# A fused RWKV-6 attention and FP4 feed-forward layer: TensorE's loop written out, and four steps moved between and along the queues of VectorE, GpSimd and ScalarE

### Which function is being tuned?

```
attention:  dx = shift(xn) - xn;   lora = tanh((xn + dx*miu_x) @ A)
            for each of five streams f in W, K, V, R, G:  xx_f = xn + dx * (lambda_f + lora_f @ B_f)
            k, v, r = xx_k @ Wk', xx_v @ Wv', xx_r @ Wr';  g = silu(xx_g @ Wg')
            w = td_miu + tanh(xx_w @ td_A) @ td_B;  decay = exp(-exp(w))
            per head, in time:  y_t = r_t @ (S + u*k_t v_t');   S = decay_t * S + k_t v_t'
            yn = group norm of y;   attention = (yn * g) @ Wo'
ffn:        q() rounds blocks of 16 to an FP4 grid with one scale a block
            h = silu(q(xn) @ q(Wgate)') * (q(xn) @ q(Wup)');   ffn = q(h) @ q(Wdown)'
```

### What was edited?

- PE's loop over steps 2 to 6 is written out, five copies of the body one behind the other; the other engines' loops stay.
- The addition of x to stream W is made in two instructions of half the width, by channel halves. The first waits only for DVE's first half (`s_wmix`) and has a semaphore of its own (`s_wxx`); PE's two products of that half wait for this alone.
- POOL's addition of G goes in front of `scale_hidden` of unit 6.
- The first key rescaling goes from POOL to DVE, behind its first query rescaling; the branches for n = 0 in POOL's function go.
- On DVE `head_stats` goes in front of `ffn_product` of unit 3; on POOL `head_rstd` in front of `rescale_keys(6)`; on ACT `head_xn` in front of `hidden_abs(2)` and of `hidden(0)`, and these two change places.

```diff
 TensorE
-                pe.wait_ge(s_mix, before(step, 5) + 1)
-                pe.wait_ge(s_xx, before(step, 5) + 1)
+                pe.wait_ge(s_wxx, through(step))
                 for k in range(HALVES):
+                    if k:
+                        pe.wait_ge(s_mix, before(step, 5) + 1)
+                        pe.wait_ge(s_xx, before(step, 5) + 1)
...
-            with pe.Fori(2, CHUNKS - 1) as step:
+            for step in range(2, CHUNKS - 1):
 ScalarE, levels
-                hidden(step, 0)
-                hidden_abs(step, 2)
                 if more:
                     head_xn(step + 1)
+                hidden_abs(step, 2)
+                hidden(step, 0)
                 hidden_abs(step, 3)
 VectorE, stream
-                    if h == 0:
+                    if h == 0 and f == W_MIX:
+                        ins.then_inc(s_wmix, 1)
+                    elif h == 0:
 VectorE, levels
                 rescale_queries(step, 0)
+                lone = dt[:, DT_AT[1]:DT_AT[1] + HBS * L].rearrange("p (n two) -> p n two", two=2)[:, :, 1]
+                k = kk[:].rearrange("p b (n two) -> p (b n) two", two=2)[:, :, 0]
+                v.tensor_tensor(k, k, lone, ALU.mult).then_inc(s_kup, 1)
...
                 ffn_round(step, 1)
+                if more:
+                    head_stats(step + 1)
                 ffn_product(step, 3)
                 rescale_queries(step, 5)
-                if more:
-                    head_stats(step + 1)
 GpSimd
+            def add_x_decay(step):
+                pool.wait_ge(s_wmix, through(step))
+                x3 = xx[:, W_MIX].rearrange("p h (b t) -> p (h b) t", b=B)
+                pool.tensor_tensor(x3[:, 0:B], x3[:, 0:B], xnt0[:, 0:B], ALU.add).then_inc(s_wxx, 1)
+                pool.wait_ge(s_mix, before(step, 5) + 1)
+                pool.tensor_tensor(x3[:, B:], x3[:, B:], xnt0[:, B:], ALU.add).then_inc(s_xx, 1)
...
-                add_x(step, W_MIX, 0)
+                add_x_decay(step)
...
-                if tail:
-                    scale_hidden(prev, 6)
                 add_x(step, G_MIX, 4)
...
                 if tail:
+                    scale_hidden(prev, 6)
                     scale_hidden(prev, 7)
...
-                rescale_keys(step, 0)
                 rescale_keys(step, 1)
...
                 rescale_keys(step, 5)
-                rescale_keys(step, 6)
                 if more:
                     head_rstd(step + 1)
+                rescale_keys(step, 6)
```

More of the change, by code:

```diff
@@ L215, in build @@
         s_z, s_xqn, s_att, s_hm, s_hqn, s_fo, s_wq = sem("s_z"), sem("s_xqn"), sem("s_att"), sem("s_hm"), sem("s_hqn"), sem("s_fo"), sem("s_wq")
+        s_wmix, s_wxx = sem("s_wmix"), sem("s_wxx")
         s_pinit, s_dx, s_xx, s_rk, s_kup, s_vb = sem("s_pinit"), sem("s_dx"), sem("s_xx"), sem("s_rk"), sem("s_kup"), sem("s_vb")
@@ L1296, in rescale_keys @@
                 pool.wait_ge(s_lev, before(step, 7) + n + 1)
-                if n:
-                    pool.wait_ge(s_kup, before(step, 7) + n)
+                pool.wait_ge(s_kup, before(step, 7) + n)
                 over = dt[:, DT_AT[m]:DT_AT[m] + HBS * L // m].rearrange("p (n two) -> p n two", two=2)[:, :, 1]
                 k = kk[:].rearrange("p b (n two m) -> p (b n) two m", two=2, m=m)[:, :, 0, :]
[L1301 to L1304, removed]
+                pool.tensor_tensor(k, k, bcast(over, m), ALU.mult).then_inc(s_kup, 1)
             def y_centre(step):
```

### What did one profiled run look like?

The page is one execution under the profiler, slowest core; times in us unless marked ns, Lnnn a source line. Parts: engine busy times, 40 slices in busy tenths (PEclk is TensorE's granted clock), DMA queues, the critical chain, the costliest instruction groups (busy, mean ns, idle before and its releaser), DMA issues.

```text
span 806.2 us, 17350 instructions
## 1 busy us (share of the span) xinstructions
PE 683.1 (85%) x6873; PEld 498.3 (62%) x6873; DVE 621.4 (77%) x1085; ACT 288.1 (36%) x500; POOL 358.5 (44%) x245
## 2 busy tenths in 40 slices
PE   0486879989989979999799897998699998998986
PEld 0143765657756767568657576476575677575765
DVE  1899868888777866788587885878757887888783
ACT  2032152533534143532425334252433425253312
POOL 2455545335443434535353352624534354533550
PEclk9888999999999989999899998999989999999999
DMA  7001000000000000000000000000000000000000
GB/s 225 16 0 27 2 2 2 0 28 28 2 1 26 2 29 1 1 27 2 29 0 1 28 26 5 0 8 22 28 2 1 26 2 28 1 1 2 28 2 26
DMA packets 13994, 13.85 MB, mean 17 GB/s; under 512 B 1888, under 2 KB 13664, under 8 KB 13920
## 3 DMA queue, kind: packets, MB, share of 16 engines
q1 hardware_dynamic: 13920, 12.73, 4.9%
HBM read 8.53 MB, written 4.19 MB: 16 GB/s over the span
## 4 chain that ended last, share of the span: by engine, by line
PE 38%; DVE 24%; issue 21%; POOL 10%; ACT 4%; SPq 2%; DMA 1%; POOLq 0%; DVEq 0%; ACTq 0%
PE gu L347 6%; PE ft L372 5%; PE pair L333 3%; PE pair L545 3%; PE pair L439 3%; POOL kk L1302 3%; POOL xx L1273 3%; DVE xx L986 3%; PE pair L322 3%; PE pair L409 2%; DVE hv L902 2%; PE pair L456 2%; POOL kk L1304 2%; PE pair L459 2%; PE ft L365 2%
## 5 line engine op out<-in xcount | busy, mean ns | idle before, releaser
L1282 POOL TENSOR_TENSOR raw<-hv,hsc 128x352 f32<-128x352 f32 x64 | 50.4, 788 | 140.3 <-DVE hv L904 140.3
L1273 POOL TENSOR_TENSOR xx<-xx,xnt 128x1024 f32<-128x1024 f32 x40 | 86.6, 2173 | 51.2 <-DVE xx L986 51.2
L333 PE MATMUL pair<-xx,wproj 128*128 128x512 f32 x192 | 98.6, 661 | 10.0 <-POOL xx L1273 10.0
L372 PE MATMUL ft<-wdn,raw 128*128 128x256 f32 (+1 forms) x384 | 96.1, 392 | 3.5 <-ACT raw L727 3.5
L347 PE MATMUL gu<-wgu_hi,xqt_hi 128*128 128x352 f32 x256 | 88.8, 347 | 8.7 <-DVE hv L1000 8.7
L1302 POOL TENSOR_TENSOR kk<-kk,dt 128x512 f32<-128x512 f32 x48 | 65.9, 1373 | 65.2 <-PE pair L409 48.1
L706 ACT ACTIVATE sg<-gu 128x352 f32<-128x352 f32 x64 | 29.7, 465 | 152.3 <-PE gu L347 152.3
L372 PEld LDWEIGHTS ft<-wdn,raw 128*128 128x128 f32 (+1 forms) x384 | 68.3, 189 | 25.6 <-issue 14.0
L347 PE MATMUL gu<-wgu_hi,xqt_lo 128*128 128x352 f32 x256 | 82.5, 322 | 0.0
L347 PE MATMUL gu<-wgu_lo,xqt_hi 128*128 128x352 f32 x256 | 82.5, 322 | 0.0
L409 PE MATMUL pair<-rr,kk 64*64 64x64 f32 (+1 forms) x2880 | 68.8, 228 | 13.5 <-POOL kk L1304 8.6
(11 more groups left out here) (143 smaller groups left out, 1356.3 us busy)
## 6 DMA issues: line engine op xcount, KB each, us to landing
xl<-in_x SPq DMA_DIRECT2D x8, 512.0 KB, 3.8
out<-raw SPq DMA_DIRECT2D x8, 512.0 KB, 3.5
raw<-in_w_gu SPq DMA_DIRECT2D x1, 1408.0 KB, 9.5
wproj<-in_w_proj SPq DMA_DIRECT2D x1, 1280.0 KB, 6.3
raw<-in_w_dn SPq DMA_DIRECT2D x1, 704.0 KB, 10.1
wblora<-in_b_lora SPq DMA_DIRECT2D x8, 32.0 KB, 1.8
walora<-in_w_lora SPq DMA_DIRECT2D x1, 160.0 KB, 2.9
wtdb<-in_td_b SPq DMA_DIRECT2D x2, 64.0 KB, 2.2
```

The lines of the kernel that those rows point to most:

```text
L333: mm = pe.matmul(to[:, h * N:(h + 1) * N], wproj[:, w, k, h * P:(h + 1) * P], xx[:, f, k, :], start=(k == 0), stop=(k == HALVES - 1))
L372: mm = pe.matmul(dn, hxt[0:w, t, :], wdn[0:w, t, :], start=(t == 0), stop=(t == KT - 1))
L1273: pool.tensor_tensor(x3, x3, xnt0, ALU.add).then_inc(s_xx, 1)
L1282: pool.tensor_tensor(blocked(to), hidden_blocks(u), bcast(hsc[:, u % 2, 0, :], BLOCK), ALU.mult).then_inc(s_hx, 1)
```

### What were the times without the change?

| | before |
|---|---|
| median of 3 runs | 810.2 us (806.6 to 817.72) |
| the profiled execution | 807.94 us, of which the span is 806.2 us |
| busy PE, DVE, POOL, ACT | 85%, 77%, 44%, 36% of the span |
| chain that ended last, by engine | PE 38%, DVE 24%, issue 21%, POOL 10%, ACT 4% |
| mean granted clock of PE | 0.958 of full |

### What was expected?

PE was taken to bound the kernel, by its waits at loop edges and for other engines. Gains of 22.3 + 11.2 + 4.2 + 7.0 + 0 = 44.7 us gave 765 us, range 755 to 788.

### Did it help?

Faster: a run takes 4.1% less time than it did.

The median fell from 810.1 us to 777.7 us (776.1 to 779.7, four executions each): ratio 0.959, 95% interval 0.952 to 0.966. It lies inside the range, but 12.2 us above the 765.5 us of the sum against the median. The profiled execution took 776.1 us (span 774.3), 31.8 us less than that of before, where the sum had 44.7.

A forecast was written before the change was run, and what follows sets the result against it.

The forecast's parts named there:

- the sum: Whole kernel: gains of 22.3 + 11.2 + 4.2 + 7.0 + 0 = 44.7 us, giving 765.5 us against the median.
- What bounds the kernel: PE, busy for 85% of the span, leads the chain that ended last; DVE follows with 77%.
- The loop: PE's four back edges: written out, each saves 5.58 us net, 22.3 us in all; low end 11.7.
- The row statistics: PE's wait for normalised rows goes whole: 1.87 us at six passages, 11.2 us.
- Stream W: Halved addition of x brings K's product 0.6 us earlier in steps 1 to 7: 4.2 us.
- Stream G: POOL's addition in front of unit 6's scaling ends PE's 1.08 us wait: 1.0 a step, 7.0 us.
- The first key rescaling: On DVE, level 1 starts 0.65 us earlier, but DVE's later product holds PE up: taken as nothing.
- the forecast: The terms' middles and most of their ends hold: 755 to 778 us, chance 70%.
- the first rival: DVE becomes the bound, held out by POOL's additions; only the loop's gain stays: 776 to 794 us, 18%.
- The second and third: PE's written-out code: stalls as before at each passage, 797 us, 8%; or starves for code, 878 us, 4%.

### Why was the prediction right, and where it was not?

**What bounds the kernel** was read rightly: PE, by waits at named places, of which the loop's edges were the largest.

**The loop.** Seven steps of 90.2 us are 631.4 us against 653.6 before: 22.2 us, the term was 22.3. That the whole step gave the size, and not the idle alone (11.7), was right, and the reason that was given, that PE works slower for a while behind the stall, is in the trace of before. Two stretches behind the second back edge, and one further on, by windows (columns as above):

```profile
390.95:397.78 6.83, 4.57 (x49) 4.43 (x48) 1.05 (x2) 1.28 (x3) 0.58 (x1) 0.50 0.01 2
397.78:421.67 23.89, 22.17 (x172) 15.44 (x170) 17.48 (x44) 8.37 (x18) 12.40 (x7) 1.00 0.00 1
421.67:425.08 3.41, 3.41 (x6) 1.51 (x5) 3.38 (x6) 0.50 (x1) 2.39 (x3) 0.50 0.00 0
```

The lower clock stands there for 6.83 us with the stall and for 3.41 us in the mixing. The loop is what costs, since the same code written out has no issue wait. By what means it stalls PE is in part visible: the DMA records of the kernel before have one 16 KB piece of code fetched at each of the eight stalls. At the first stall of an edge the fetch begins 0.15 to 0.31 us after PE fell idle, and at all eight PE goes on 1.4 to 1.8 us after the piece has landed; at the written-out passage a piece is fetched at 202.0 us while PE works on. So a fetch goes with each stall, which speaks for code that the jump makes the engine wait for; no run has the jump without the fetch, and that the fetch is the cause is not shown. The Trainium skill's 51 and 108 ns (Advanced Engine Details and Errata, Control Flow Timing) are no price for an edge of this loop: the run that differs in this line alone gained 20.5 us, 5.1 us for each of four edges.

**The row statistics.** 89.65 - 87.88 = 1.77 us a step, the term was 1.87. The cover that was argued for the later product and query rescaling on DVE held: level 6 waits for one once, in step 0 (2.3 us, where it had waited 1.9 us for POOL before), and in no later step. By seven steps that is 12.4 us, where the term had 11.2 for six.

**Stream W.** 88.37 - 87.88 = 0.49 us a step, 3.4 us in place of 4.2. The half additions take 1.20 and 1.19 us, not the estimated 1.11; L513 waits 0.58 us, where the prediction wanted at most 0.5; and PE waits for K as well:

```profile
310.31 1.20 POOL L1281 TENSOR_TENSOR xx<-xx,xnt 128x512 f32<-128x512 f32 x1 [3.12 <-DVE xx L989]
...
311.45 1.19 POOL L1283 TENSOR_TENSOR xx<-xx,xnt 128x512 f32<-128x512 f32 x1
...
312.59 2.19 POOL L1288 TENSOR_TENSOR xx<-xx,xnt 128x1024 f32<-128x1024 f32 x1
...
312.79 0.65 PE L513 MATMUL pair<-xx,wtda 128*64 128x256 f32 x4 [0.58 <-POOL xx L1283]
```

**Stream G: the step that failed.** "PE is ready at 169.31 - 1.08 = 168.23" took PE's readiness from before as given. PE has the transposes of the feed-forward's input in front of G's product, and these wait for DVE's product of unit 7, which stands behind the rounding that the earlier addition holds out. The term of 7.0 us measured -0.05 us a step, nothing. The text even said that DVE's rounding could be first to go or last, and that the two exclude each other; it priced that for POOL alone and asked of DVE only who reads the scaling. The question that it didn't ask of each operation that can be held out is: what is queued behind it, and does PE wait for that? The kernel with unit 7's product first got the 1.0 us that had been summed and 0.4 more; what the 0.4 come from is not shown.

What the trace shows here agrees with the Trainium skill (SBUF — State Buffer, Who interferes with whom), by which a DVE instruction with two SBUF inputs contends with a GpSimd instruction that reads SBUF: L907 and POOL's addition have two SBUF inputs each, and DVE's, the later to start, ends 0.38 us after POOL's, 2.38 us in place of 0.53. In the kernel with unit 7's product first L1005, with one input in PSUM, took 0.51 us although POOL's addition began in the middle of it, and that addition took 2.17 us.

**The first key rescaling**: 0.1 us a step, 0.7 in all, taken as nothing. Right, and by the working given: what it gains at level 1 comes out, nearly all of it, at DVE's products.

**The sum again.** 22.2 + 12.4 + 3.4 + 0 + 0.7 = 38.7 us if all seven steps were 87.88; in fact 38.4 (653.6 - 615.2). The span has 31.9. Of the 6.5 us between, 3.2 are the two longer steps, at the lower clock. Another 1.6 are the end, from the last recurrence on, by windows of before and after:

```profile
764.70:806.10 41.40, 30.82 (x234) 25.63 (x234) 25.57 (x62) 8.77 (x20) 11.74 (x9) 1.00 0.04 15
```
```profile
731.20:774.30 43.10, 32.50 (x234) 26.78 (x234) 25.54 (x62) 9.38 (x20) 11.72 (x9) 0.96 0.04 14
```

PE has the same 234 products and is busy 1.68 us longer. The last 1.7 us are the start up to the first recurrence; there the clock differs as well (0.77 against 0.82 from 60 to 89 us), but the work of step 0 is arranged differently too, and the two were not told apart. Five profiled kernels with the changed kernel's step 0 (itself, G back, unit 7's product first, and the two with unread products but without the last rescaling on DVE) reach the first recurrence between 112.0 and 115.7 us, so the 1.7 us are less than what this start varies by. The prediction had no term for the clock in the changed kernel. That the unread products give some of it back as time is likely but not shown: 774.8 against 777.7 us, with overlapping intervals.

**The rivals.** By time alone the result doesn't decide: 777.7 us lies at the upper end of the forecast's 755 to 778 and inside the first rival's 776 to 794. The steps decide. That rival, DVE as the bound with only the loop's gain left, has its mechanism at one place, stream G, and costs 7 us there; of what else it gave up, the row statistics and stream W stayed. The second and third had no issue wait to stand on.

### What carries over to other kernels?

Price an operation that can be held out by what stands behind it on its queue, not by its own length: here a rounding held out for 1.76 us (2.28 in place of 0.52) cost PE nothing where scalings stood behind it, and held out for 1.85 us (2.38 in place of 0.53) it cost 1.25 us a step where a product that PE waits for did. A wait that is removed must be followed one step further back on the engine that had waited, to the instruction in front of it, as the transposes here stood in front of G's product. A stall at a loop's edge was here best priced by comparing whole steps with and without it, and edits that are covered by it must be made together with it, or they measure as less than they are worth.

### What was not expected of the hardware?

PE's granted clock fell to its lower level in single stretches of 3.40 us behind a wait of 0.92 us and four products of 32 rows, in two of seven steps that are otherwise alike, at 1.7 us each; three unread products of 512 columns in front of the wait left no stretch at the lower clock between 118 and 746 us in the three profiled kernels that had them. In each of the other eight that were profiled with the loop written out, one to three stretches at the lower clock, of 3.4 or 6.8 us, begin there. In which steps it falls without them was not predictable from the rows: in the kernel with unit 7's product first it fell once, at 240.6 us.
